# Weighing and summing expert results in a six-layer mixture-of-experts kernel: from VectorE, ScalarE and GpSimd to TensorE matmuls with diagonal matrices

**Trace summary.** One profiled execution on the slowest core, in us unless ns is written; L12 is line 12 of the kernel. 1 busy time (PEld: TensorE's weight loads), 2 busy tenths in 40 slices (PEclk: granted clock), 3 DMA queues, 4 the chain that ended last, 5 costly groups with the idle time before them and its releaser, 6 DMA issues.

```text
span 986.2 us, 17450 instructions
## 1 busy us (share of the span) xinstructions
PE 760.4 (77%) x5348; PEld 673.0 (68%) x5348; DVE 511.6 (52%) x1511; ACT 498.7 (51%) x1403; POOL 451.4 (46%) x462
## 2 busy tenths in 40 slices
PE   5599995577979877589998389986076898899930
PEld 5499995366777765589998368985032566699930
DVE  5556553778475752645554572211788933701106
ACT  4166664335353533156665416764367644177724
POOL 2266653213131322066664307777585411177765
PEclk9599998689999998689999657998577999589975
DMA  5689994163505000459995355993200001479913
GB/s 158 187 261 317 322 303 156 48 153 79 139 2 139 1 1 22 165 182 311 322 306 185 117 193 155 315 286 123 86 0 1 1 1 43 155 216 289 326 62 108
DMA packets 60651, 153.78 MB, mean 156 GB/s; under 512 B 11082, under 2 KB 29459, under 8 KB 60560
## 3 DMA queue, kind: packets, MB, share of 16 engines
q1 hardware_dynamic: 50576, 134.03, 42.4%
q0 software_dynamic: 9984, 18.65, 7.0%
HBM read 134.21 MB, written 20.25 MB: 157 GB/s over the span
## 4 chain that ended last, share of the span: by engine, by line
PE 61%; DVE 19%; POOL 7%; issue 4%; DMA 4%; ACT 3%; SPq 1%; POOLq 0%; ACTq 0%; DVEq 0%
PE bank L749 7%; PE bank L693 7%; PE bank L695 7%; PE bank L757 7%; PE bank L703 7%; PE bank L1209 3%; PE bank L1199 2%; DMA y_in<-y_rows 2%; POOL y_rows L389 2%; PE bank L671 2%; PE bank L1172 2%; DVE stats L299 2%; PE bank L628 1%; POOL xin L1385 1%; DVE rowmax L1292 1%
## 5 line engine op out<-in xcount | busy, mean ns | idle before, releaser
L382 POOL DMA_INDIRECT xg<-xn_rows,gidx x156 | 150.6, 966 | 177.5 <-DVE gidx L903 111.9
L389 POOL DMA_INDIRECT y_rows<-yo,sidx x156 | 155.3, 996 | 70.5 <-issue 40.4
L925 DVE SCALAR_TENSOR_TENSOR hid<-bank,weights,act_ring 128x128 f32<-128x128 f32 x312 | 109.4, 351 | 110.9 <-ACT act_ring L558 110.6
L558 ACT ACTIVATE act_ring<-bank,weights 128x128 f32<-128x128 f32 x312 | 114.6, 367 | 73.9 <-DVE hid L925 42.3
L749 PE MATMUL bank<-xt,weights 128*128 128x128 f32 x624 | 123.9, 285 | 3.6 <-issue 2.8
L693 PE MATMUL bank<-xt,weights 128*128 128x128 f32 x624 | 123.1, 280 | 0.7 <-ACT xt L551 0.7
L695 PE MATMUL bank<-xt,weights 128*128 128x128 f32 x624 | 122.7, 279 | 0.0
L703 PE MATMUL bank<-hid,weights 128*128 128x128 f32 x624 | 120.8, 276 | 0.0
L757 PE MATMUL bank<-hid,weights 128*128 128x128 f32 x624 | 119.9, 277 | 0.0
L931 DVE COPY yo<-bank 128x128 f32<-128x128 f32 x156 | 44.6, 286 | 144.7 <-PE bank L764 137.3
L749 PEld LDWEIGHTS bank<-xt,weights 128*128 128x128 f32 x624 | 98.3, 201 | 4.2 <-issue 3.2
(11 more groups left out here) (238 smaller groups left out, 1590.8 us busy)
## 6 DMA issues: line engine op xcount, KB each, us to landing
weights<-glu_pack SPq DMA_DIRECT2D x78, 772.5 KB
weights<-mlp_pack SPq DMA_DIRECT2D x78, 514.5 KB, 5.9
v_sb<-v_rows SPq DMA_DIRECT2D x48, 180.0 KB, 6.4
y_in<-y_rows SPq DMA_DIRECT2D x32, 256.0 KB, 5.1
xn_rows<-xm_tok SPq DMA_DIRECT2D x16, 256.0 KB, 2.4
v_rows<-vd SPq DMA_DIRECT2D x16, 256.0 KB, 2.8
xg<-xn_rows,gidx POOLq DMA_INDIRECT x156
y_rows<-yo,sidx POOLq DMA_INDIRECT x156
```

Source lines behind the costliest of these rows:

```text
L382: pool.indirect_dma_start(out=xg[:, xg_place(m, j), :], out_offset=None, in_=xn_dram.ap()[:, :], in_offset=bass.IndirectOffsetOnAxis(ap=gi ...
L389: pool.indirect_dma_start(out=y_dram.ap()[0:2 * NT * P, :], out_offset=bass.IndirectOffsetOnAxis(ap=sidx[:, j:j + 1], axis=0), in_=yo[:, j ...
L558: act.activation(act_ring[:, k % 4, :], banks[k % 4][:, 0:TS], m.func, bias=weight(m, j, m.bias_act + c, 1)).then_inc(sem(st + "_act"), 1)
L925: nc.vector.scalar_tensor_tensor(hid[:, k % 4, :], banks[k % 4][:, TS:2 * TS], weight(m, j, m.bias_lin + c, 1), act_ring[:, k % 4, :], ALU ...
```

**Timings so far.**

| what | value |
|---|---|
| median of three runs | 990.45 us (990.28 to 996.53) |
| the profiled execution's own time | 988.16 us |
| its span, first to last instruction | 986.2 us |
| mean granted TensorE clock | 0.857 of full |
| busy | TensorE 77%, VectorE 52%, ScalarE 51%, GpSimd 46% |
| loaded and stored | 153.8 MB, mean 156 GB/s |

**Task.**

```python
# glu, used twice: x = x + 0.5 * ffn(layernorm(x))
h = einsum(xf, W0) + b0;  g = silu(einsum(xf, W1) + b1)
y = einsum(h * g, W2) + b2                 # per expert, 8 experts, hidden size 512
out = einsum('te,etd->td', combine, y)     # combine: two non-zero weights per token
# mlp, used twice: x = x + 0.5 * ffn(layernorm(x))
out = 0.5 * gelu(flat @ shared_W + shared_b)
out = out + combine[:, e:e+1] * (gelu(flat @ W1[e] + b1[e]) @ W2[e] + b2[e])   # summed over e
out = (out - mean) * rsqrt(var + eps) * gamma + beta
```

**Change tried.**

- Weighing and summing go to TensorE. While the last results travel, ScalarE makes 32 diagonal matrices `diag` = identity times w (line by line the token's weight; 128x128 each). TensorE then multiplies each with the 128 rows of `y_in` and lets k = 0 and k = 1 accumulate in a PSUM bank, one bank a block (`tail_pe`). For mlp the shared part is first put in the bank by a matmul with the identity. Ten warm-up matmuls stand after the wait for the scatters.
- VectorE adds the bank to `x_tok` in one instruction a block for glu; for mlp its moments and ScalarE's scale and bias read the bank. The gamma multiplication goes from GpSimd to VectorE. GpSimd keeps only the powers.
- The glu layers' adds move into the entry of the next layer: before an mlp layer each block's add is followed by that block's moments; before attention block 0's add and moments come first, then the other three adds, then the normalisation. TensorE no longer waits for `x_done` at the entry of a layer behind glu.
- GpSimd in the glu loop: all gathers, then all scatters, as in mlp; `xg` is used as 39 places.
- `xm_tok` and `xT_sb` now lie in `diag`.

```diff
-            if not m.gated:
-                ...
-            for j in range(XSLOTS):
+            for j in range(NTILE):
                 gather(pool, n, st, m, j)
             for j in range(NTILE):
-                if j + XSLOTS < NTILE:
-                    gather(pool, n, st, m, j + XSLOTS)
-                if j >= BEHIND:
-                    scatter(pool, n, st, m, j - BEHIND)
-            ...
-            sums_pool(pool, n, st, m)
+                scatter(pool, n, st, m, j)
+            if not m.gated and not feeds(n):
+                power = plain_tail_pool(pool, n, st)
+                for b in range(NBLK):
+                    power(b)
 ...
         def tail_act(act, n, st, m):
-            for b in range(1, NBLK):
-                act.wait_ge(sem(st + f"_y_in0{b}"), st.at(f"_y_in0{b}", 16))
-                for t in range(TPB * b, TPB * (b + 1)):
-                    ins = act.activation(y_in[:, 0, t, :], y_in[:, 0, t, :], ACT.Copy, scale=w_tok[:, 0, t:t + 1])
-                ins.then_inc(sem(st + "_y_first"), 1)
+            for b in range(NBLK):
+                for k in range(2):
+                    for t in range(TPB * b, TPB * (b + 1)):
+                        ins = act.activation(diag[:, k, t, :], ident[:, :], ACT.Copy, scale=w_tok[:, k, t:t + 1])
+                ins.then_inc(sem(st + "_diag"), 1)
 ...
+        def tail_pe(pe, n, st, m):
+            into = tail_banks(m)
+            pe.wait_ge(sem(st + "_yo"), st.at("_yo", NTILE))
+            if not m.gated:
+                for b in range(NBLK):
+                    nc.tensor.matmul(into[b][:, :], ident[:, :], sh_tok[:, tail_block(b), :], start=True, stop=False)
+            pe.wait_ge(sem(st + "_scattered"), st.at("_scattered", 16 * NTILE))
+            for _ in range(10):
+                nc.tensor.matmul(banks[6][:, 0:P], ident[:, :], ident[:, :], start=True, stop=True)
+            for b in range(NBLK):
+                pe.wait_ge(sem(st + "_diag"), st.at("_diag", b + 1))
+                for k in range(2):
+                    pe.wait_ge(sem(st + f"_y_in{k}{b}"), st.at(f"_y_in{k}{b}", 16))
+                    for t in range(TPB):
+                        u = TPB * b + t
+                        ins = nc.tensor.matmul(into[b][:, t * P:(t + 1) * P], diag[:, k, u, :], y_in[:, k, u, :],
+                                               start=m.gated and k == 0 and t == 0, stop=k == 1 and t == TPB - 1)
+                ins.then_inc(sem(st + "_sum"), 1)
 ...
+        def gated_tail_dve(v, n, st, m):
+            def out_add(b):
+                tb = tail_block(b)
+                v.wait_ge(sem(st + "_sum"), st.at("_sum", b + 1))
+                nc.vector.tensor_tensor(x_tok[:, tb, :], x_tok[:, tb, :],
+                                        tail_banks(m)[b][:, :].rearrange("p (t d) -> p t d", d=D), ALU.add).then_inc(
+                    x_done(n), 1)
+                v.wait_ge(x_done(n), x_at(n, b + 1))
 ...
-            if n:
+            if n and not order[n - 1][1] == "glu":
                 pe.wait_ge(x_done(n - 1), x_at(n - 1, NBLK))
```

104 lines of the change are left out of this document (31 added, 73 removed).

**After the run.** The edit saved 1.0% of the run time.

The changed kernel takes 983.31 us (median of 12 runs, 972.92 to 987.16); the kernel before, in the same comparison, 990.37 us (12 runs, 988.29 to 997.74). The comparison gives a ratio of 0.9896 with a 95% interval of 0.9867 to 0.9925: faster, by about 1%. The profiled execution of the changed kernel took 984.19 us, span 982.4, near its median; that of before was 988.16, span 986.2.

What follows compares the result with a forecast made beforehand. Glu loops bound by TensorE with DMA close behind; only tail work after the loads' landing shrinks. Tails 3.0 + 4.4 + 4.6 + 5.2 = 17.2, less 4.0 for loops: 13.2 us off 990.45, so 977.3; range 970.5 to 984.5.

Steps and rivals of the forecast that it cites:

- Gathers ahead of scatters: Glu loops: scatter catch-up leaves DMA no spare, TensorE waits for weights at the turn; 2.0 us lost a loop, 4.0 in all.
- no stall: Rival, glu loops: the five places cover the dip, so nothing is lost there; 973.3 us, chance 0.22.
- weights starve: Rival, glu loops' scatter burst: queues share engines evenly, weights get 161 GB/s, 12.3 us lost a loop; 997.9 us, chance 0.07.
- turn-taking of queues: Glu loops: DMA engines take packets in turn from every queue with work, so a GpSimd backlog takes turns from the weights.
- First glu tail: First glu loop's end to attention's normalisation: TensorE's sums replace weighing, normalisation at 177.3; gain 3.0 us (2.0 to 4.9).
- the 9 to 12 that the prediction gave as a sign: Sign of being right, in the tails: the last sum comes 9 to 12 us after SyncE's first load.
- Second glu tail: Second glu loop's end through next entry's gates: 5.5 us earlier, less for gates and transposes at 1.2 GHz; gain 4.4 (3.0 to 6.3).
- First mlp tail: Into RWKV's entry: GpSimd's last power and residual pieces come earlier; gain 4.9, taken as 4.6 us for friction (3 to 6).
- theory B: Experiments' theory, last mlp entry: clock fell because TensorE stood idle 2.48 us before first transposes; filled, logits some 4.5 us earlier.
- Last mlp tail: Load to last add: gain 5.2 us (3.5 to 6); GpSimd's two late products of 1.3 us go, worth more than the weighing.
- VectorE on the banks: Tails: moments and adds reading PSUM cost no more than from SBUF if already one element a cycle; nothing to 0.3 us a block.

Runs made afterwards that it cites:

- the two experiments with the order alone: Changed kernel with only the glu loops' old gather and scatter order back: 975.13 us; kernel before with only all gathers ahead of all scatters: 998.24 us.
- old order: Changed kernel with glu loops' gathers and scatters as before (six gathers ahead, scatters three tiles behind): 975.13 us, ratio 0.9831.
- changed, again: The changed kernel once more, unaltered, for a second profile: 986.72 us, one run.
- old order, last entry filled: Changed kernel with the glu loops' former gather and scatter order and six more warm-ups in the last mlp layer's entry: 970.23 us, ratio 0.9805.

**Why the prediction was right, and where not.**

The forecast was 977.3 us, and 983.31 came, inside the range of 970.5 to 984.5 and 6.0 us above the forecast. The direction was right, and the gain 7.1 us by the medians and 10.3 by the ratio, of the 13.2 forecast. The mechanism held at the tails and at the turn in the glu loops; the number owes something to luck, since 8.3 us that the forecast did not have at all were partly paid for by 2.0 us of unforeseen gain and by loops that lost less than it said. Point by point:

**Gathers ahead of scatters: right in place and size.** Over the seven profiles of either order in the table the first glu loop takes 1.8 us more with the new order (124.6 against 122.8) and the second 1.7 (124.6 against 122.8), against 2.0 forecast for each. The stops came ahead of a tile's first matmul 57 us into the loop, at the turn, and not in the rest of the burst, as rows 8 and 9 had shown for mlp. That the order causes them is shown by the two experiments with the order alone. That they are waits for weights follows by elimination and from the queues: the profile names no releaser, the two other things waited for were there, and the weights' queue moved 0.95 MB in 5 us at the turn and not 1.45. The rivals "no stall" and "weights starve" are both ruled out by these profiles. The turn-taking of queues that the prediction drew from the Trainium skill ("DMA: Bandwidth & Descriptors", section "Queues, rings and completion order") agrees with the turn, where GpSimd's queue took 34.6% of the engines' time and the weights' share fell to 59.5%. In the burst behind it the same view gives GpSimd's queue 14.6% (105 to 110 us), and TensorE was whole, 15.00 of 15 us.

**First glu tail: 2.2 us and not 3.0.** The clock did rise, 2.9 us into the warm-ups. The sums began 3.8 us behind the first load and took 7.7 us, priced at 7.0, so the last was ready at 178.4, 11.5 us behind the load; the forecast had 10.7. What followed took the 2.0 us that it had. When the clock rises decides about 1 us here: with the new order and the ten warm-ups the tail took 13.3 and 13.5 us in the two profiles in which it rose 2.9 us into them, and 14.4 to 14.6 in the three in which it rose 5.5 to 5.9 us into them. The last sum of the other three tails came 12.4 to 12.6 us behind its load, outside the 9 to 12 that the prediction gave as a sign.

**Second glu tail: the step that was mis-sized.** The working had 5.5 us and took 1.1 off for "the gates and transposes may run at 1.2 GHz". With the old order the stretch shrank by 5.1 to 5.2 us in four profiles, close to the working's 5.5, though by two errors that nearly cancel: VectorE's first add began 6.0 us behind the load and not 6.5, and ahead of the last normalisation ScalarE was held 0.85 us by a copy of an earlier block from a bank, for which there was no term. With the new order it shrank by 2.0 in all four profiles with the ten warm-ups and nothing added to that entry. Between the two lie the clock's steps, which in two profiles of each kind stand alike against the tail's first load:

| | fell | rose | fell again | logits |
|---|---|---|---|---|
| changed | -0.7 | +6.1 | +19.8 | +24.4 |
| changed, again | -1.0 | +5.8 | +19.5 | +24.5 |
| old order | +0.7 | +4.1 | +21.2 | +21.4 |
| old order, last entry filled | +0.6 | +4.0 | +21.1 | +21.3 |

With the new order it was down for 6.8 us and not 3.4, so VectorE's first add began 7.3 us behind the load and not 6.0; and it fell again 1.4 us sooner behind the load, ahead of the last block's transposes, which with the gates behind them took 1.9 us longer. That is the 3.1 us. Against the forecast's own terms the first add was 0.8 us later than worked out, ScalarE's copy 0.85, and the low clock in the last block cost 1.9 where 1.1 was allowed. So the new order costs 1.2 us in the loop and 3.1 more in the tail behind it. In the first profiles of the two kernels the first fall stands at the same moment, 542.0, while the first load moved from 542.68 to 541.23: the second loop's longer time put the tail on the other side of it. What sets that moment is not settled.

**First mlp tail: 5.3 to the last power, 4.6 forecast.** The place was right: the chain runs on GpSimd. With the old order it was 6.3, just above the range of 3 to 6. But the gain did not pass on whole. The rest of RWKV took 104.2 us where before took 100.6. Of this, 0.85 is the twelve residual pieces (14.13 us, before 13.28), which lie on the chain that ended last in both profiles. Over the rest the low clock lasted longer, as half-microsecond windows show: 743.4 to 757.0 and 784.3 to 791.1, 20.4 us, against 752.3 to 762.6 and 789.9 to 793.3, 13.7 us, before. That these make the rest of the 3.6 us is argued; no run here tests it.

**The last mlp entry: no term at all, and the largest miss.** The forecast took every stretch outside the tails and glu loops as fixed. This one took 10.5 us where before took 5.8, in six of nine profiles of kernels that have TensorE's sums in the mlp tails and no added warm-ups there, and in none of three with these. The granted clock narrows it down. In all six the clock stood at full through the eight warm-ups, TensorE then stood 2.48 us, and the clock fell 5.9 to 6.1 us after the first warm-up. In the three with added warm-ups it also stood at full there, TensorE never stood more than 0.8 us at a time ahead of the transposes, and it fell only behind the last gate. The three that kept it without added warm-ups had a low stretch of 3.4 us just there, as the kernel before has: from the first warm-up in two, from just ahead of the first transposes in the third (which then took 6.0 us), and it was back for the rest. So of nine profiles alike up to there the six with the stop fell and the three without it did not, and 970.23 against 975.13 us of the median says the same: theory B. Why the clock then stayed down through more than ten microseconds of unbroken work is open.

**Last mlp tail: 4.6, forecast 5.2.** Right in size; wrong in the reason, as the run with gamma on GpSimd shows. The clock's rise moves it by 1 us: 19.8 to 19.9 us in the two profiles with the new order in which it rose 6.1 us after the first warm-up, 18.6 and 18.8 in the two in which it rose 2.9 us after it.

**VectorE on the banks.** Moments of a block read from a bank took 0.89 us for the four pieces, from SBUF 0.86; an add with a bank 0.69, as in the earlier trace rows without one. The prediction quoted the Trainium skill ("VectorE: DVE Perf Modes", section "Why PSUM operands drop a tier") for a bank operand at one element a cycle; the traces agree that it cost nothing here.

**The sum.** In the profile the tails give 14.1 of 17.2, the loops take 2.6 of 4.0; the difference of 4.1 us to before, up to the end of the last add, is then -14.1 + 2.6 - 2.0 + 3.6 + 4.7 + 0.8 and 0.3 more in rows that moved little. With the old order and the entry's clock kept, 970.23 us, the whole gain is there: the ratio of 0.9805 is 19 us of before's 989.5, against 17.2 for the four tails (18.5 in its profile).

**What stays open.** What makes the clock fall at one place in one kernel and not in the next. Two microseconds of delay at the start changed nothing at the second tail and the last entry, work in the gaps changed it at both, and leaving the ten warm-ups out cost 7.5 to 8.5 us in one kernel and nothing clear of noise in another. Why the scatters' packets take so much of the engines' time at the turn, and not later, was not looked into.

**What to carry to other kernels.**

Where TensorE's clock goes up and down more than ten times in a span, an edit has a second effect: it shifts the stretches at the low clock over other work. Here that was worth -2 to +5 us a place, as much as a tail's own gain; so give each short TensorE-bound stretch behind the edit a term of its own, and read the change stretch by stretch, not from the total. A delay of 1 to 2 us in a loop bound by TensorE need not be paid only once: here the tail and entry behind it came out 3.1 us longer. And split a bundle of edits: the order of the gathers cost 7 us of a change whose other parts are worth 17.

**What was not expected of the hardware.**

- The clock stayed at its lower level through unbroken work. In the last mlp entry it fell at 825.3 and had not risen by 836, with TensorE busy all of each window from 826; in the kernel before it fell at 824.0, at the start of the warm-ups, and was back at 827.4.
- It fell while TensorE was busy 1.8 to 2.0 us of every 2 (560 to 564 in the changed kernel).
- In the four tails of the changed kernel's execution it rose 2.9, 6.0, 5.8 and 6.1 us after TensorE's first warm-up, of ten each time.
- GpSimd's twelve residual pieces took 14.13 us and 13.28 before, the same instructions at the same sizes; the first of them took 2.21 us and 0.80. The cause is not known.
- At the turn from gathers to scatters (90 to 95 us) GpSimd's queue took 34.6% of the DMA engines' time for 0.18 MB; with the old order it took 7.3% for 0.14 MB.
